# Rounding and splitting in the transition on VectorE and ScalarE instead of GpSimd, routing matmuls behind block 0's outputs

**Profile.** The page is one execution under the profiler, slowest core; times in us unless marked ns, Lnnn a source line. Parts: engine busy times, 40 slices in busy tenths (PEclk is TensorE's granted clock), DMA queues, the critical chain, the costliest instruction groups (busy, mean ns, idle before and its releaser), DMA issues.

```text
span 838.6 us, 23209 instructions
## 1 busy us (share of the span) xinstructions
PE 790.8 (94%) x9188; PEld 709.0 (85%) x9188; DVE 587.2 (70%) x1461; ACT 386.9 (46%) x928; POOL 370.1 (44%) x401
## 2 busy tenths in 40 slices
PE   8999999999999999999978999999999999999950
PEld 7888888888888888888767999898999999999950
DVE  3578878879788887978887447645565456655875
ACT  4544645545554554645442336433444344433661
POOL 4453184563827547283584651232333232224530
PEclk9999999999999999999999999999999999999985
DMA  9932221232302223221507144632455313427489
GB/s 318 348 98 77 77 94 61 85 102 86 122 27 97 86 99 108 77 76 57 185 25 206 52 71 124 173 70 52 102 135 121 52 20 94 123 25 222 114 225 311
DMA packets 86377, 96.37 MB, mean 115 GB/s; under 512 B 7071, under 2 KB 82117, under 8 KB 86289
## 3 DMA queue, kind: packets, MB, share of 16 engines
q1 hardware_dynamic: 70656, 77.48, 28.6%
q0 software_dynamic: 15360, 17.35, 11.3%
q10 hardware_dynamic: 272, 0.26, 0.1%
HBM read 51.91 MB, written 52.04 MB: 124 GB/s over the span
## 4 chain that ended last, share of the span: by engine, by line
PE 81%; ACT 6%; DVE 4%; DMA 4%; issue 3%; POOL 2%; POOLq 0%; DVEq 0%; ACTq 0%
PE bS L1017 8%; PE bY L1047 6%; PE bS L952 6%; PE bS L954 6%; PE bS L953 6%; PE bQ L953 5%; PE bQ L954 5%; PE bQ L952 5%; PE bV L952 4%; PE bY L952 3%; PE bY L953 3%; PE bY L954 3%; PE bV L953 3%; PE bV L954 3%; PE bY L1038 3%
## 5 line engine op out<-in xcount | busy, mean ns | idle before, releaser
L610 POOL DMA_INDIRECT sums<-y,to x64 | 109.7, 1714 | 213.0 <-ACT y L816 165.8
L1316 DVE TENSOR_TENSOR s_sb<-bS,cmask 128x1024 f32<-128x1024 f32 x128 | 150.3, 1215 | 6.0 <-PE bS L1017 4.8
L543 POOL DMA_INDIRECT slots<-x1g,idx_g x128 | 126.4, 988 | 40.1 <-issue 34.8
L952 PE MATMUL bS<-inT_hi,w_lo 128*128 128x512 f32 (+1 forms) x320 | 112.6, 352 | 2.5 <-ACT hid L864 1.9
L954 PE MATMUL bS<-inT_hi,w_hi 128*128 128x512 f32 (+1 forms) x320 | 111.4, 348 | 0.0
L953 PE MATMUL bS<-inT_lo,w_hi 128*128 128x512 f32 (+1 forms) x320 | 111.3, 348 | 0.0
L808 ACT ACTIVATE hid<-bS 128x512 f32<-128x512 f32 x96 | 57.5, 599 | 73.1 <-PE bS L954 71.2
L952 PE MATMUL bY<-w_hi,hid_lo 128*128 128x256 f32 x256 | 75.1, 293 | 5.0 <-DVE hid_lo L1530 4.4
L1479 DVE TENSOR_TENSOR w_lo<-w_raw,w_hi 128x512 fp32r<-128x512 f32 x52 | 34.4, 689 | 61.7 <-ACT w_hi L798 61.7
L1017 PE MATMUL bS<-q_exp,kT 32*128 32x256 f32 x1024 | 73.4, 400 | 1.5 <-ACT kT L708 1.2
L954 PE MATMUL bY<-w_hi,hid_hi 128*128 128x256 f32 x256 | 73.0, 285 | 0.0
(11 more groups left out here) (187 smaller groups left out, 2138.6 us busy)
## 6 DMA issues: line engine op xcount, KB each, us to landing
slots<-rows SPq DMA_DIRECT2D x16, 544.0 KB, 9.5
x_sb<-in_L_attn_X SPq DMA_DIRECT2D x16, 512.0 KB, 4.0
w_raw<-in_L_ffn_wi SPq DMA_DIRECT2D x8, 1024.0 KB, 6.9
w_raw<-in_L_ffn_wo SPq DMA_DIRECT2D x8, 1024.0 KB, 5.7
sums<-x1g SPq DMA_DIRECT2D x16, 512.0 KB, 3.0
xin<-in_L_attn_X SPq DMA_DIRECT2D x15, 512.0 KB, 5.7
rows<-slots SPq DMA_DIRECT2D x14, 544.0 KB, 4.6
x<-sums SPq DMA_DIRECT2D x5, 1024.0 KB, 6.1
```

Source lines behind the costliest of these rows:

```text
L543: pool.indirect_dma_start(slots, bass.IndirectOffsetOnAxis(ap=idx_g[:, j:j + 1], axis=0), x1g[:, half * TPS + t, :], None, bounds_check=la ...
L610: pool.indirect_dma_start(sums, bass.IndirectOffsetOnAxis(ap=to[n % 2][:, j:j + 1], axis=0), y[n % 2][:, j, :], None, compute_op=ALU.add). ...
L952: pe.matmul(o, w_lo, y_hi, start=first, stop=False)
L1316: dve.tensor_tensor(s_sb[r % 2][:, 2 * half:2 * half + 2, :, :, :].rearrange("p i h j q -> p (i h j) q"), bS[half][:, :, :].rearrange("p i ...
```

**Old kernel.**

| what | us |
|---|---|
| median of 3 runs (lowest, highest) | 839.02 (838.7, 840.15) |
| the profiled execution's own time | 840.35 |
| its span | 838.6 |
| PE busy | 790.8 (94%) |
| DVE busy | 587.2 (70%) |
| ACT busy | 386.9 (46%) |
| POOL busy | 370.1 (44%) |

**Task.**

```python
W = cumsum(einsum('blhd,blhe->blhde', K, V), axis=1)
x = layernorm(x + einsum('blhd,blhde->blhe', Q, W).reshape(B, L, D) @ Wo)
dispatch, combine = routing(xg, w_router)          # softmax, top 2, place in the expert
expert_in  = einsum('gth,gtec->gech', xg, dispatch)
h          = gelu(einsum('gech,ehf->gecf', expert_in, wi))
expert_out = einsum('gecf,efh->gech', h, wo)
x = layernorm(x + einsum('gech,gtec->gth', expert_out, combine))
```

**Patch.** POOL no longer rounds hidden tiles 5 to 7 of block 0, and no longer splits w1 of expert 1. DVE rounds the three hidden tiles; ACT rounds the four pieces of w1 between its gelus, and DVE takes their differences, ahead of the last group's choice of experts. DVE writes the first half of x1g after the differences of block 1's rows instead of ahead of them. PE's routing matmuls of the last group come after all four rows of outputs of block 0 instead of after two.

```diff
@@ POOL
         scatter(G - 2, 1, range(3, 8))
-        for f in CAST_FIRST:
-            pool.wait_ge(gelu_done, f + 3)
-            pool.tensor_copy(hid_hi[:, f, :], hid[f % 2][:, :]).then_inc(pool_cast, 1)
-        pool.wait_ge(resid, TILES)
-        pool.wait_ge(w1_ld, 32)
-        for i in range(PIECES):
-            split_piece(w1_raw, w1_hi[1], w1_lo[1], i, w1_done)
@@ ACT
         for f in range(2, FT):
             gelu(0, f)
+            if f == 4:
+                act.wait_ge(resid, TILES)
+                act.wait_ge(w1_ld, 32)
+            if f >= 4:
+                split_hi(w1_ld, w1_raw, w1_hi[1], 1, f - 4, w1_second_hi)
@@ PE
         turn_rows(1, 1, 1)
-        for j in range(0, 2):
+        for j in range(BLK_G):
             outputs(0, 0, 0, j)
         places(G - 1)
-        for j in range(2, BLK_G):
-            outputs(0, 0, 0, j)
@@ DVE
         def split_hidden(n, f):
             dve.wait_ge(gelu_done, FT * turn(n) + f + 3)
             dve.tensor_copy(hid_hi[:, f, :], hid[f % 2][:, :]).then_inc(hid_hi_done, 1)
-            dve.wait_ge(hid_hi_done, FT * turn(n) + f + 1 - (0 if isinstance(n, int) and n == 0 else len(CAST_FIRST)))
+            dve.wait_ge(hid_hi_done, FT * turn(n) + f + 1)
@@ DVE
         variance(dve, ln, norm[1])
-        low_first(5)
+        split_hidden(0, 5)
+        split_hidden(0, 6)
+        split_hidden(0, 7)
         inverse_root(dve, ln, norm[1])
-        low_first(6)
         scale_logits(1, ln)
         shift_logits(rt, ln)
-        low_first(7)
-        write_x1(G - 1, 0)
         rows_lo(1)
         slot_tokens(1, 1, 1, 1)
+        write_x1(G - 1, 0)
+        for i in range(PIECES):
+            split_lo(w1_raw, w1_hi[1], w1_lo[1], i, w1_second_hi, i + 1, w1_done)
         choose_first(G - 1, rt)
         choose_second(G - 1, rt)
         find_slots(G - 1, rt)
```

More of the change, by code:

```diff
@@ L42 @@
 ACT_LAST = 3
-CAST_FIRST = (5, 6, 7)
 EMPTY_DMAS = SLOTS // (BLK_G * CAP) + 1
@@ L265, in layer @@
     added, added_seen = [m.sem(f"added{g}") for g in range(G)], m.sem("added_seen")
+    w1_second_hi = m.sem("w1_second_hi")
     w1_hi_done, w2_hi_done, w1_done, w2_done = (m.sem(n) for n in ("w1_hi_done", "w2_hi_done", "w1_done", "w2_done"))
@@ L1527, in _ @@
         groups(dve, of_group)
-        def low_first(f):
-            dve.wait_ge(pool_cast, CAST_FIRST.index(f) + 1)
-            dve.tensor_tensor(hid_lo[:, f, :], hid[f % 2][:, :], f32(hid_hi[:, f, :]), ALU.subtract).then_inc(hid_done, 1)
         slot_tokens(0, 0, 0, 1)
@@ L1562, in low_hidden @@
         def low_hidden(b, q, f):
-            dve.wait_ge(hid_hi_done, FT * sub_turn(b, q) + f + 1 - len(CAST_FIRST))
+            dve.wait_ge(hid_hi_done, FT * sub_turn(b, q) + f + 1)
             dve.tensor_tensor(hid_lo[:, f, sub_cols(q)], hid_part(f), f32(hid_hi[:, f, sub_cols(q)]),
```

**After the run.** The edit saved 0.51% of the run time.

| | before | after |
|---|---|---|
| median (lowest, highest), 7 runs each | 839.57 (838.70, 841.88) | 835.43 (833.84, 837.14) |
| ratio, 95% interval | | 0.9949 (0.9935 to 0.9962) |
| the profiled execution's own time | 840.35 | 835.85 |
| its span | 838.6 | 834.1 |

A forecast was written before the change was run, and what follows sets the result against it. The prediction took VectorE to bound the step from attention to the experts, with TensorE waiting. Block 1's hidden tiles ending at 458.9 against 464.1 gave 5.2 us, about 4.8 passed on: 834.2 us, range 831.8 to 837.2.

The forecast's parts named there:

- VectorE's chain: VectorE between attention and experts: block 0's hidden splits end at 430.6 us, choice of experts at 444.8, block 1's first split starts at 451.6.
- block 0's last hidden difference: VectorE in the kernel before: this operation ends at 436.6 us, behind GpSimd's casts.
- TensorE up to the routing: TensorE on block 0: outputs 0 and 1 until 435.2 us, wait until 436.7, outputs 2 and 3 until 442.4, wait until 444.8.
- What is given back: Block 1's hidden matmuls start about 8 us earlier, but the fifth tile waits for VectorE's first split until about 453.4.
- The step that was mis-sized: TensorE on block 1: its eight hidden tiles end at 458.9 us against 464.1 before, 5.2 us earlier.
- the slow clock: TensorE after a wait: one row of outputs after the routing took 4.5 us instead of 2.85; partly hidden in the fifth tile's wait.
- passed on: Behind block 1's hidden tiles TensorE is busy without gaps, so about 4.8 of the 5.2 us reach the whole time.
- The way in which it could have ended slower: GpSimd's sums stretch VectorE's x1g and differences; block 1's first split comes at 457.5, time about 841 us; chance of slower 0.04.

**Why the kernel became faster, and where the forecast was off.**

**The main cause.** In the stage between attention and the experts, VectorE's chain of operations decides when TensorE may go on, and GpSimd's rounding and splitting ran beside it and stretched it: the write of x1g (the last group's normalised rows) took 3.68 us instead of 1.38. With GpSimd free and the routing matmuls behind all of block 0's outputs, the stage takes 31.23 us instead of 35.71. Of these 4.48 us, 3.10 are shorter waits of TensorE (5.10 us instead of 8.20) and 1.38 are fewer matmuls at the lower clock. Both halves are needed: with the work moved off GpSimd alone the stage is 0.05 us shorter, with the routing moved alone 1.74, with both 4.48. This rests on one profile of each half and on the waits in it; the whole times, with gains of 2.4 (0.8 to 4.2) and 3.7 us (2.1 to 5.2) by the halves, do not separate them. The moved work lets TensorE start block 0's outputs early, and the moved routing lets it do all four before it waits for the choice of experts; with the first half alone it only waits 9.07 us there instead of 3.76. That GpSimd's work can cost this much just by running beside VectorE's, without making it wait for a result, is shown by the changed kernel with eight operations on GpSimd whose results nobody uses: 840.00 us against 836.23, the stage at 35.47 us instead of 31.26, and a VectorE difference at 1.67 us instead of 0.69. In the kernel before, VectorE also waited 1.41 us for a result of GpSimd. How much of the gain is this wait, how much the stretching, and how much VectorE's new order (hidden splits first, x1g later) isn't separated; the new order was not run by itself. The Trainium skill, "SBUF — State Buffer", section "SBUF: two separate sides", says that the two engines share a pair of ports which, for some kinds of VectorE operation, among them those with two inputs in SBUF beside a GpSimd operation that reads SBUF, the one that starts first holds for its whole instruction while the other is blocked. The stretched rows agree with that, above all a VectorE step with two inputs, on 128x4 elements, that took 1.14 us instead of 0.16 and ended 0.02 us after the GpSimd operation beside it, which had started first.

**VectorE's chain.** The forecast had VectorE's last hidden split of block 0 end at 430.6 (measured 430.9), x1g at 1.4 us (1.38), the choice at 444.8 (444.7), the first split of block 1 at 451.6 (451.1). These steps held; undisturbed durations were the right ones to use. Counted from the turn of block 1's rows, which came 0.53 us later in the changed profile, the choice was 0.6 us and the split 1.0 us earlier than forecast. One reading of the kernel before was wrong: the forecast put block 0's last hidden difference, which ended at 436.6, behind GpSimd's roundings. The last of these ended at 431.04, and the difference started at 435.92 without a wait, behind VectorE's own root, logits and shift. Its place in VectorE's order and the stretched steps ahead of it held it. The forecast was not harmed, since the change moved it in that order.

**TensorE up to the routing.** Forecast: outputs 0 and 1 until 435.2, a wait until 436.7, outputs 2 and 3 until 442.4, a wait until 444.8. Measured: a wait of 1.04 us until 436.7, the end at about 442.7, a wait of 2.08 until 444.75. Held.

**What is given back.** The forecast said that of the 8 us by which block 1's hidden matmuls start earlier, part goes to a wait for VectorE's first split, until 453.4. The fifth tile started at 453.0 after a wait of 1.98. Held, and shown: with VectorE's four differences of the weights w2, which stood ahead of that split, put between the later splits, this wait goes, and the stage is 3.68 us shorter still.

**The step that was mis-sized.** The forecast let block 1's eight hidden tiles end at 458.9 and took the slow clock, which it looked for behind the routing, as partly hidden in that wait; for the matmuls behind the wait it put nothing. They ended at 460.2. Behind the routing the clock was full, but behind the second wait eight matmuls came at 0.43 us instead of 0.23, which is 1.6 us on the path. Counted from the turn of block 1's rows, the fifth tile had started 0.9 us earlier than forecast, so of the 1.6 us 0.7 are left: the stage gained 4.48 us against the 5.2 forecast, and the time 4.1 against 4.8 passed on. That the size came out so near is in part luck: the lower clock that was left out and VectorE's chain, which came earlier, partly cancel.

**The way in which it could have ended slower** was that GpSimd's sums, now issued beside VectorE, stretch it as the splitting had. It did not happen: x1g took 1.38 and the four differences 2.50 us. The one that was slowed was GpSimd: its first sum took 3.60 us beside VectorE's four differences of the weights w1; with those moved to an earlier place it took 1.60. No engine waits for GpSimd in this stage after the change.

**What to carry to other kernels.**

Before work is given to an idle GpSimd, look at what VectorE does at that time: eight GpSimd operations of some 9 us in all made VectorE 5.7 us later here, though none of their results was wanted. When an engine's order is changed, follow the next wait on the engine that feeds it: of the 8 us by which block 1's matmuls started earlier, 3.6 came back as a wait for a split that stood behind differences nobody needed yet, and as the lower clock behind that wait. And work belongs in a gap of the engine that sets the time: the same four differences of w1, put into VectorE's wait of 2.33 us, shortened the stage by another 3.76 us, of which 1.6 are the clock.

**What the runs showed of the hardware.**

A TensorE wait of about 2 us does not have the same price each time. With the change the two longest are 2.08 us ahead of the routing and, some 8 us later, 1.98 us ahead of block 1's fifth tile; behind the second the granted clock went to the lower level, 1.2 GHz, for eight matmuls (0.43 us from matmul to matmul instead of 0.23; the mean granted from 450 to 460 us is 0.83). The second profile of the same kernel shows eight such matmuls too, after four at 0.23. With either of the two waits taken away, the other stayed (2.04 and 2.07 us) and the clock stayed at 2.4 GHz: 1.6 us of each of those two gains of 3.7 is the clock. Here, to take away a wait of 2 us was worth more than its length, with another one of that length in the stage.

The time of a whole kernel scattered by 3 to 6 us between its runs, while the stage of the changed kernel came out as 31.23 and 31.26 us in two profiles. For a change in one stage the distance between two instructions that both kernels have was the better measure.
